# Feed-forward blocks: a new order for GpSimd, the bias row on VectorE, and a different split of PSUM banks

**Trace summary.** One profiled execution on the slowest core, in us unless ns is written; L12 is line 12 of the kernel. 1 busy time (PEld: TensorE's weight loads), 2 busy tenths in 40 slices (PEclk: granted clock), 3 DMA queues, 4 the chain that ended last, 5 costly groups with the idle time before them and its releaser, 6 DMA issues. The chain is left out here.

```text
span 3340.8 us, 48505 instructions; the slowest of 8 cores (3306.9 to 3340.8 us)
## 1 busy us (share of the span) xinstructions
PE 2590.7 (78%) x16805; PEld 1561.4 (47%) x16869; DVE 1631.8 (49%) x2242; ACT 1003.5 (30%) x1355; POOL 1096.2 (33%) x1043
## 2 busy tenths in 40 slices
PE   4999999048989898988603240799899999989996
PEld 2455555034545454544302210656665665665662
DVE  4666665645666666666545632023323323323324
ACT  1455555024444444443201100312221221221220
POOL 1111110114676666667322221322332232232221
PEclk9999999579999999999755565899999999999998
DMA  7977774634656464646399700753454454454440
GB/s 170 232 209 208 231 212 130 85 95 136 149 137 148 132 147 131 154 133 142 71 216 236 196 38 18 257 180 133 175 192 164 165 196 171 164 196 166 162 165 13
DMA packets 145132, 522.31 MB, mean 156 GB/s; under 512 B 20762, under 2 KB 21530, under 8 KB 124412
## 3 DMA queue, kind: packets, MB, share of 16 engines
q0 software_dynamic: 54272, 274.05, 31.4%
q1 hardware_dynamic: 90620, 245.15, 24.1%
HBM read 492.93 MB, written 118.59 MB: 183 GB/s over the span
## 5 line engine op out<-in xcount | busy, mean ns | idle before, releaser
L1801 PE MATMUL ps_w<-tT_s,ring_w 128*128 128x256 bf16 x4864 | 562.0, 280 | 62.1 <-DMA ring_w<-w1b,idxW_s 55.4
L1801 PEld LDWEIGHTS ps_w<-tT_s,ring_w 128*128 128x128 bf16 x4864 | 484.3, 100 | 142.1 <-issue 76.0
L1776 ACT ACTIVATE hT_s<-ps_w,b1j_s 128x256 bf16<-128x256 f32 x608 | 284.8, 473 | 859.8 <-PE ps_w L1801 851.9
L1815 PE MATMUL ps_o<-woS_s,hT_s 128*128 128x512 bf16 x2375 | 525.4, 380 | 3.0
L893 PE MATMUL ps_s<-A_bf_s,xlT_s 128*128 128x400 bf16 x2048 | 393.4, 350 | 88.4 <-ACT S_s L846 83.2
L357 PE MATMUL ps_sc<-G_bf_s,xT_s 128*128 128x408 bf16 x2048 | 399.4, 339 | 4.4 <-ACT xT_s L293 4.4
L783 PE MATMUL ps_x<-P_s,xl_s 128*128 128x401 bf16 x2048 | 376.6, 337 | 15.8 <-DVE acc_s L967 9.8
L1815 PEld LDWEIGHTS ps_o<-woS_s,hT_s 128*128 128x128 bf16 x2432 | 235.5, 98 | 286.6 <-issue 8.5
L893 PEld LDWEIGHTS ps_s<-A_bf_s,xlT_s 128*128 128x128 bf16 x2048 | 205.7, 102 | 259.3 <-issue 134.1
L928 DVE TENSOR_TENSOR gmax_s<-gmax_s,S_s 128x800 f32<-128x800 f32 x127 | 164.3, 1293 | 271.4 <-ACT S_s L846 225.8
L824 POOL TENSOR_TENSOR acc_s<-acc_s,sB_s 128x802 f32<-128x802 f32 x120 | 261.7, 2181 | 101.8 <-DVE acc_s L967 94.8
(11 more groups left out here) (288 smaller groups left out, 2556.7 us busy)
## 6 DMA issues: line engine op xcount, KB each, us to landing
x_in<-x SPq DMA_DIRECT2D x128, 512.0 KB, 6.1
xi_s<-x SPq DMA_DIRECT2D x128, 512.0 KB, 5.1
xlnT<-xT_s SPq DMA_DIRECT2D x128, 256.0 KB, 2.8
w1b<-w1p POOLq DMA_DIRECT2D x32, 1024.0 KB, 13.6
xlT_s<-xlnT SPq DMA_DIRECT2D x128, 256.0 KB, 4.4
y1x<-y1x_s SPq DMA_DIRECT2D x32, 514.0 KB, 10.3
xq_in<-xq SPq DMA_DIRECT2D x32, 512.0 KB
woS_s<-wof POOLq DMA_DIRECT2D x4, 2048.0 KB, 72.2
```

Of the source, the lines that this page charges most:

```text
L1776: e.activation(hT[j % 2][:, f, :], ps_w[n % 3][:, 0:BLK], AF.Gelu, bias=b1j[j % 2][:, f:f+1]).then_inc(m_gl, 1)
L1801: mm = e.matmul(ps_w[n % 3][:, 0:BLK], ring[c % RING][:, k, (f%4)*128:(f%4+1)*128], tT[j % 2][:, k, :], start=(k == 0), stop=(k == 7))
L1815: e.matmul(ps_o[tt][:, hf*512:(hf+1)*512], hT[j % 2][:, f, tt*128:(tt+1)*128], woS[:, f, hf*512:(hf+1)*512], start=(f == 0), stop=False)
```

**Old kernel.**

| measure | before |
|---|---|
| median of 3 executions | 3343.26 us (3336.22 to 3437.04) |
| profiled execution, its own time | 3342.34 us |
| profiled execution, span of core 0 (slowest) | 3340.8 us |
| spans of the other cores | 3306.9 to 3320.9 us |
| mean granted TensorE clock, core 0 | 0.897 |
| TensorE matmul busy | 2590.7 us (78%) |
| VectorE busy | 1631.8 us (49%) |
| GpSimd busy | 1096.2 us (33%) |
| ScalarE busy | 1003.5 us (30%) |
| TensorE busy, 2740 to 2840 us | 93.69 us, clock 0.98 |

**Reference program.**

```python
logits = t @ W_router                      # t = layernorm(x1, eps=1e-5), (32768, 1024)
expert = argmax(logits, axis=-1)           # 4 experts
h = gelu(t @ W1[expert] + b1[expert])      # 1024 -> 4096, exact gelu
y = h @ Wo + bo + t                        # 4096 -> 1024
y = layer_norm(y, gamma, beta, eps=1e-12)
out = x1 + layernorm(y, eps=1e-5)
```

**Change tried.** The loop of GpSimd's program is reordered: four weight chunks of the first block are issued ahead of the loop, each iteration issues the last four of its own block and then the first four of the next, and the work for the finished block is cut into five parts between them. The second layer's bias row is no longer added by two matmuls a tile; it is loaded on all partitions, and VectorE adds it to the scaled residual before the second layer's result is ready, in one more pass. The tiles in PSUM are split anew: first-layer tiles have two banks in place of three, and turned rows have two in place of one. Declarations and waits follow (a load and its semaphore count are moved from an earlier stage).

```diff
@@ -1220,7 +1219,6 @@
         def _(e):
             last_row = e.to_reg(QTOK - 1)
             e.dma_start(wr_sb.ap(), wr_d.rearrange("(kc p) f -> p kc f", p=128)).then_inc(f_wr, 16)
-            e.dma_start(bof_sb[:, :], bof_d).then_inc(f_wr, 16)
             e.wait_ge(f_gi, 1)
             for c in range(8):
                 e.indirect_dma_start(xg[:, c, :], None, x_d,
...
@@ -1649,6 +1647,7 @@
     phe = contextlib.ExitStack()
     gam_b = sbuf(phe, "gam_b_s", [128, D], F32)
     bet_b = sbuf(phe, "bet_b_s", [128, D], F32)
+    bof_b = sbuf(phe, "bof_b_s", [128, D], F32)
     ring = [sbuf(phe, f"ring{i}_w", [128, 8, 512], BF16) for i in range(RING)]
     b1j = [sbuf(phe, f"b1j{i}_s", [128, 32], F32) for i in range(2)]
     tg = [sbuf(phe, f"tg{i}_s", [128, D], BF16) for i in range(TPB)]
...
@@ -1661,9 +1660,9 @@
     mw = [sbuf(phe, f"mw{i}_s", [128, 2], F32) for i in range(2)]
     vf = [sbuf(phe, f"vf{i}_s", [128, 1], F32) for i in range(2)]
     rr = [sbuf(phe, f"rr{i}_s", [128, 1], F32) for i in range(2)]
-    ps_w = [psum(phe, f"ps_w{i}", [128, 512], F32) for i in range(3)]
+    ps_w = [psum(phe, f"ps_w{i}", [128, 512], F32) for i in range(2)]
     ps_o = [psum(phe, f"ps_o{i}", [128, D], F32) for i in range(2)]
-    ps_g = psum(phe, "ps_g_s", [128, D], BF16)
+    ps_g = [psum(phe, f"ps_g{i}", [128, D], BF16) for i in range(TPB)]
 
     sems_a.close()
     m_cld = sem("m_cld")
...
@@ -1720,14 +1720,12 @@
                 e.indirect_dma_start(ring[n % RING][:, :, :].rearrange("p k f -> p (k f)"), None, w1b_d[q],
                                      IndirectOffsetOnAxis(idxW[:, j:j+1], 0)).then_inc(m_w1[n % RING], 16)
 
-            def inverse_roots(j, tt):
-                for k in range(2):
-                    n = 2 * (TPB * j + tt) + k
-                    e.wait_ge(m_var, n + 1)
-                    e.tensor_scalar(vf[k][:, :], mw[k][:, 1:2], (1e-12, 1e-5)[k], None, ALU.add
-                                    ).then_inc(m_pch, 1)
-                    e.wait_ge(m_pch, n + 1)
-                    e.tensor_tensor(rr[k][:, :], vf[k][:, :], mhalf[:, :], ALU.pow).then_inc(m_rs, 1)
+            def inverse_root(j, tt, k):
+                n = 2 * (TPB * j + tt) + k
+                e.wait_ge(m_var, n + 1)
+                e.tensor_scalar(vf[k][:, :], mw[k][:, 1:2], (1e-12, 1e-5)[k], None, ALU.add).then_inc(m_pch, 1)
+                e.wait_ge(m_pch, n + 1)
+                e.tensor_tensor(rr[k][:, :], vf[k][:, :], mhalf[:, :], ALU.pow).then_inc(m_rs, 1)
 
             def rows_out(j, tt):
                 e.wait_ge(m_out, TPB * j + tt + 1)
...
@@ -1735,32 +1733,42 @@
                                      ot[tt][:, :], None, bounds_check=last_row, oob_is_err=False
                                      ).then_inc(m_ow[tt], 16)
 
+            def epilogue(j, part):
+
+                if j < 0:
+                    return
+                if part == 0:
+                    residual_in(j)
+                    inverse_root(j, 0, 0)
+                    inverse_root(j, 0, 1)
+                elif part < 3:
+                    inverse_root(j, 1, part - 1)
+                else:
+                    rows_out(j, part - 3)
+
             rows_in(0)
+            for q in range(4):
+                weights(0, q)
             for j in range(NB):
-                weights(j, 0)
-                weights(j, 1)
                 if j + 1 < NB:
                     rows_in(j + 1)
-                if j >= 2:
-                    residual_in(j - 2)
-                weights(j, 2)
-                weights(j, 3)
-                if j >= 2:
-                    inverse_roots(j - 2, 0)
+                epilogue(j - 2, 0)
                 weights(j, 4)
                 weights(j, 5)
-                if j >= 2:
-                    rows_out(j - 2, 0)
-                    inverse_roots(j - 2, 1)
+                epilogue(j - 2, 1)
                 weights(j, 6)
                 weights(j, 7)
-                if j >= 2:
-                    rows_out(j - 2, 1)
+                epilogue(j - 2, 2)
+                epilogue(j - 2, 3)
+                if j + 1 < NB:
+                    weights(j + 1, 0)
+                epilogue(j - 2, 4)
+                if j + 1 < NB:
+                    for q in range(1, 4):
+                        weights(j + 1, q)
             for j in (NB - 2, NB - 1):
-                residual_in(j)
-                for tt in range(TPB):
-                    inverse_roots(j, tt)
-                    rows_out(j, tt)
+                for part in range(5):
+                    epilogue(j, part)
             for tt in range(TPB):
                 e.wait_ge(m_ow[tt], 16 * NB)
 
...
@@ -1773,7 +1781,7 @@
                 for f in range(32):
                     n = 32 * j + f
                     e.wait_ge(m_h, n + 1)
-                    e.activation(hT[j % 2][:, f, :], ps_w[n % 3][:, 0:BLK], AF.Gelu,
+                    e.activation(hT[j % 2][:, f, :], ps_w[n % 2][:, 0:BLK], AF.Gelu,
                                  bias=b1j[j % 2][:, f:f+1]).then_inc(m_gl, 1)
 
         @blk.tensor
...
@@ -1782,10 +1790,10 @@
                 for tt in range(TPB):
                     n = TPB * j + tt
                     e.wait_ge(m_tg[tt], 16 * (j + 1))
-                    if n:
-                        e.wait_ge(m_trc, n)
+                    if j:
+                        e.wait_ge(m_trc, n - 1)
                     for c in range(8):
-                        tr = e.transpose(ps_g[:, c*128:(c+1)*128], tg[tt][:, c*128:(c+1)*128], id_bf[:, :])
+                        tr = e.transpose(ps_g[tt][:, c*128:(c+1)*128], tg[tt][:, c*128:(c+1)*128], id_bf[:, :])
                     tr.then_inc(m_tr, 1)
 
             def hidden(j):
...
@@ -1795,10 +1803,10 @@
                     if f % 4 == 0:
                         c = 8 * j + f // 4
                         e.wait_ge(m_w1[c % RING], 16 * (c // RING + 1))
-                    if n >= 3:
-                        e.wait_ge(m_gl, n - 2)
+                    if n >= 2:
+                        e.wait_ge(m_gl, n - 1)
                     for k in range(8):
-                        mm = e.matmul(ps_w[n % 3][:, 0:BLK], ring[c % RING][:, k, (f%4)*128:(f%4+1)*128],
+                        mm = e.matmul(ps_w[n % 2][:, 0:BLK], ring[c % RING][:, k, (f%4)*128:(f%4+1)*128],
                                       tT[j % 2][:, k, :], start=(k == 0), stop=(k == 7))
                     mm.then_inc(m_h, 1)
 
...
@@ -1812,11 +1820,8 @@
                         e.wait_ge(m_oc, n - 1)
                     for f in range(32):
                         for hf in range(2):
-                            e.matmul(ps_o[tt][:, hf*512:(hf+1)*512], hT[j % 2][:, f, tt*128:(tt+1)*128],
-                                     woS[:, f, hf*512:(hf+1)*512], start=(f == 0), stop=False)
-                    for hf in range(2):
-                        mm = e.matmul(ps_o[tt][:, hf*512:(hf+1)*512], ones_row[0:1, 0:128],
-                                      bof_sb[:, hf*512:(hf+1)*512], start=False, stop=True)
+                            mm = e.matmul(ps_o[tt][:, hf*512:(hf+1)*512], hT[j % 2][:, f, tt*128:(tt+1)*128],
+                                          woS[:, f, hf*512:(hf+1)*512], start=(f == 0), stop=(f == 31))
                     mm.then_inc(m_o, 1)
 
             transposes(0)
...
@@ -1839,7 +1844,7 @@
                     if j >= 2:
                         e.wait_ge(m_h, 32 * (j - 1))
                     e.tensor_copy(tT[j % 2][:, :, tt*128:(tt+1)*128],
-                                  ps_g[:, :].rearrange("p (k f) -> p k f", k=8)).then_inc(m_trc, 1)
+                                  ps_g[tt][:, :].rearrange("p (k f) -> p k f", k=8)).then_inc(m_trc, 1)
 
             def stats(k, src):
                 e.bn_stats(st7[k][:, 0:6], src[:, 0:512])
...
@@ -1849,12 +1854,14 @@
 
             def finish(j, tt):
                 n = TPB * j + tt
+                e.wait_ge(m_y1[tt], 16 * (j + 1))
+                ch.add(e.scalar_tensor_tensor(t2[:, :], y1g[tt][:, 0:D], y1g[tt][:, D:D+1], bof_b[:, :],
+                                              ALU.mult, ALU.add))
+                e.wait_ge(vch.sem, ch.n)
                 e.wait_ge(m_o, n + 1)
-                e.wait_ge(m_y1[tt], 16 * (j + 1))
                 for hf in range(2):
-                    a = e.scalar_tensor_tensor(t2[:, hf*512:(hf+1)*512], y1g[tt][:, hf*512:(hf+1)*512],
-                                               y1g[tt][:, D:D+1], ps_o[tt][:, hf*512:(hf+1)*512],
-                                               ALU.mult, ALU.add)
+                    a = e.tensor_tensor(t2[:, hf*512:(hf+1)*512], t2[:, hf*512:(hf+1)*512],
+                                        ps_o[tt][:, hf*512:(hf+1)*512], ALU.add)
                 a.then_inc(m_oc, 1)
                 e.wait_ge(m_oc, n + 1)
                 stats(0, t2)
...
@@ -1875,7 +1882,7 @@
                 e.wait_ge(vch.sem, ch.n)
```

(6 more changed lines are left out.)

**Estimate beforehand.** The prediction took TensorE to set the order in the feed-forward stage, its idle time there being what can be won. Savings of 87 us less 13 us for banks and 3 us at the end gave net 71 us: 3272 us, range 3245 to 3310.

**Outcome.** Change in run time: -3.3%.

The kernel after takes 3226.19 us (median of 9 executions), the kernel before 3335.89 us (median of 10, among them the three of the table above). The ratio is 0.9665, 95% interval 0.9646 to 0.9685, or 105 to 118 us less. Some executions of each kernel had a die at a lower granted clock; the medians include them, the ratios leave them out.

A forecast was written before the change was run, and what follows sets the result against it.

The forecast's parts named there:

- The four chunks ahead: GpSimd's order: with four chunks ahead and one root between them, chunks should be issued when their buffer comes free.
- The waits for weight chunks: Feed-forward TensorE: 53.0 us in 19 waits, taken as 55 us, goes, less some 5 us that stay.
- small gaps next to these waits: TensorE gaps beside the chunk waits, not in the recorded 53.0 us; the term was taken as 55 us to include them.
- Two banks for first-layer tiles: First layer: a tile waits for the Gelu of the tile before last; adds 6 to 30 us, 13 likely.
- The second turn of rows no longer waits: Turned rows: the second turn stops waiting for the copy of the first; saves 1.01 us a block, 17 us.
- The bias matmuls: Second layer on TensorE: removing them saves 0.53 us a tile over 38 tiles, 20 us.
- The longer end from VectorE's extra pass: VectorE: about 1.2 us more a row tile, showing only at the kernel's end; adds some 3 us.
- The forecast's other side: First layer: two banks stall every tile by 0.2 us, 122 us, outweighing the saving; kernel about 3380 us.

**Why the prediction was wrong.**

The forecast was 3272 us, 71 us less than before; measured were 112 us less (ratio 0.9665), below the range. The direction and the list of things that change were right; two terms of the sum were not.

The main cause of the outcome is one inverse root in GpSimd's order. It waited 5.44 us for VectorE in front of the load of the seventh of a block's eight weight chunks, so that chunk was issued 9.84 us behind the sixth, where one is used every 3.5 us, and TensorE ran dry in each of the 17 blocks from the third on. Moving this root alone behind the last two chunks, with nothing else changed, gave a ratio of 0.9778 (0.9711 to 0.9844); the whole new order alone gave 0.9773 (0.9705 to 0.984), about 76 us less. That is two thirds of the gain. The four chunks ahead, which the prediction named beside the roots, added nothing that can be told apart.

- The waits for weight chunks, "I take 55 us, less some 5 us that stay": the step that failed. The mechanism was right, and the waits went from 55.4 to 1.7 us. But TensorE's granted clock was 0.50, 1.2 GHz, for some time behind most of these waits, and the first-layer matmuls were busy for 562.0 us and then for 538.1. The term was 53.7 + 23.9 = 78 us, not 50. The prediction allowed 2 us for "small gaps next to these waits" and nothing for slow matmuls. It could have been read from the trace before. The 256 first-layer matmuls of a block take 28.1 us at the steady pace of its first 160 (17.59 us), and from the first of them to the next turn of rows it was 31.3 to 35.0 us, 32.7 in the mean of the 17 blocks. The 4.6 us between them, times 17, are 78 us. With a stall of another origin put into the kernel after, the clock fell to 0.50 behind all 19 stalls, and stayed there while the DMA engines stood nearly still, so the idle time is what costs it. It does not do so each time: in the kernel before the clock was 0.50 behind 12 of the 17 waits, and stayed at 1.00 behind five of 2.44 to 2.67 us; what decides there is not shown. The Trainium skill, "TensorE: Matmul & The Clock Gate", section "HAM oscillation — how this bites in real kernels", describes a matmul kernel that falls back to the half clock in each wait for a DMA; the traces here agree for waits of 2.92 us and longer in the kernel before, and in part for shorter ones.
- Two banks for first-layer tiles, "on the edge", 13 us: nothing. This term, too, was mis-sized. The prediction counted 0.01 to 0.05 us a tile because a bank would be ready 1.77 us after a tile's first matmul and wanted at 1.76; the pace of the Gelus, 0.87 us, is the same with three banks and with two. The likely value was put on the wrong side of a difference that the rows could not resolve.
- The second turn of rows no longer waits, 17 us: 22 us in the profiled execution, 19.1 us of waits and 3.0 us of transposes that became shorter; 1.18 us a block and not 1.01. The prediction's own 1.01 us, taken for all 19 blocks, would have been 19 us.
- The bias matmuls, 20 us: 1.27 us a block, 24 us in 19 blocks. From one second-layer tile's last matmul to the next tile's first it is 0.53 us, but the 64 matmuls behind it are also 0.11 us slower. The kernel before with this part alone gave no ratio, and with the bias matmuls put back into the kernel after, the ratio of 0.9717 (0.9655 to 0.9779) also holds that of the kernel after, 0.9665; the size rests on the traces.
- The longer end from VectorE's extra pass, 3 us: 3.8 us. From the end of TensorE's last matmul to the end of the span it was 28.2 us and is 32.0.

The measured terms give 78 + 22 + 24 - 3.8 = 120 us. The profiled executions differ by 124.8 us; 2.5 us of that lie ahead of the first turn of rows, at 2102.25 and 2099.72 us, which no term counts.

The forecast's other side, a stall of 0.2 us on each tile, didn't occur.

**What to carry to other kernels.**

Size a wait from the length of its stage against the steady pace of the same instructions, not from the list of waits: TensorE's slow time behind a wait counts as busy, and here it was 24 us on top of 54. In an engine that both issues loads and computes, look for the one instruction that waits for another engine ahead of a load whose buffer is already free; moving one such root was worth as much as the whole new order, within what the intervals can tell apart. A buffer that comes free within a hundredth of a microsecond of being wanted is better entered as a range around zero than as a loss.

**What the runs showed that was not expected.**

- In the kernel before an idle stretch of 2.36 us was followed by a granted clock of 0.50, and five of 2.44 to 2.67 us were not. The 1.01 us between the turns was not followed by it either: in the kernel with GpSimd's new order alone the clock was 1.00 from 2556 to 2615 us, with one such stretch inside, and the first-layer matmuls were busy for 537.2 us.
- A transfer of 512 bytes by SyncE that waited for TensorE and released it again held TensorE for 4.9 us in the mean (92.3 us in 19 waits), twice what was expected; longest 7.9 us. It was issued while chunk loads were on the way.
- With the bias on VectorE and GpSimd's order as before, core 7's chunk waits were 58.6 us, and 71.3 us in the kernel before. That may come from an earlier variance, but no run tested it, and in the one profile of the kernel before they are 55.4 us on core 0 and 71.3 on core 7.
